# Last layer's near rows: one product of 32-bit one-hots and a 32-bit table, in place of a table in three 16-bit parts

### Which function is being tuned?

```python
head_emb = entity_emb[head]
tail_emb = entity_emb[tail]
rel_emb = relation_emb[relation_type]
ricci = _l2_normalize(tail_emb + rel_emb)
hyper_head = expmap0(head_emb)
hyper_tail = expmap(tail_emb, hyper_head)
hyper_rel = expmap(rel_emb, hyper_head)
res = project(mobius_add(hyper_tail, hyper_rel))
res = logmap(res, hyper_head) + ricci * 1e-07
res = jax.nn.relu(res)
sums = jnp.zeros((n_entities, res.shape[-1]), res.dtype).at[head].add(res)
counts = jnp.zeros((n_entities,), res.dtype).at[head].add(1.0)
return sums / jnp.clip(counts, 1.0, None)[:, None]
```

### What was edited?

The one-hots of the near product become 32-bit instead of 16-bit, and so do the two rows of keys in DRAM that they are made from. The table in SBUF is held once in 32 bits; before, it was three bf16 parts whose sum is the row. So the product of a tile is one matmul instruction on 32-bit operands where it was three on 16-bit ones, and the vector work that split the table into parts goes. The head keys that the second one-hots (sum_hot) are compared with become 16-bit. Some tensors that only earlier layers use are freed before the last layer, which makes room.

```diff
-        row_h, row_k = sb("row_h", [P, 7, P], F16), sb("row_k", [P, 7, P], F16)
+        row_h, row_k = sb("row_h", [P, 7, P], F32), sb("row_k", [P, 7, P], F32)
...
-    K.head_row, K.kind_row = dr("head_row", [7 * P * P], F16), dr("kind_row", [7 * P * P], F16)
+    K.head_row, K.kind_row = dr("head_row", [7 * P * P], F32), dr("kind_row", [7 * P * P], F32)
...
-        K.tail_ids, K.head_keys = sb("tail_ids", [P, S3], I32), sb("head_keys", [P, S3], F32)
+        K.tail_ids, K.head_keys = sb("tail_ids", [P, S3], I32), sb("head_keys", [P, S3], F16)
...
-        table = sb("near_table", [P, SB, 3, PW3], BF16)
+        table = sb("near_table", [P, SB, PW3], F32)
...
-    near_hot = [sb(f"near_hot{r}", [P, GQ, P], F16) for r in range(HOTS)]
+    near_hot = [sb(f"near_hot{r}", [P, GQ, P], F32) for r in range(HOTS)]
...
-                    for n in range(3):
-                        ins = e.matmul(hr[(u * FILLS + g) % 2][:, c:c + PW3], near_hot[u % HOTS][:, k, :], rows[:, bass.ds(at[k] + n * PW3, PW3)], start=n == 0, stop=n == 2)
+                    ins = e.matmul(hr[(u * FILLS + g) % 2][:, c:c + PW3], near_hot[u % HOTS][:, k, :], rows[:, bass.ds(at[k], PW3)], start=True, stop=True)
...
-            for n in range(3):
-                v.tensor_copy(table[0:BN, :, n, 0:RW], ptab[:, :, :]).then_inc(l.sem, l.add(1))
-                settle()
-                if n < 2:
-                    tt(ptab[:, :, :], ptab[:, :, :], table[0:BN, :, n, 0:RW], ALU.subtract)
-                    settle()
+            v.tensor_copy(table[0:BN, :, 0:RW], ptab[:, :, :]).then_inc(l.sem, l.add(1))
...
-                for n in range(3):
-                    v.tensor_copy(table[BN:P, :, n, RW:PW3], r.unsqueeze(1).to_broadcast([NK, SB, RW])).then_inc(l.sem, l.add(1))
-                    settle()
-                    if n < 2:
-                        tt(r, r, table[BN:P, 0, n, RW:PW3], ALU.subtract)
-                        settle()
+                v.tensor_copy(table[BN:P, :, RW:PW3], r.unsqueeze(1).to_broadcast([NK, SB, RW])).then_inc(l.sem, l.add(1))
```

More of the change, by code:

```diff
@@ L452, with keep_common @@
     pass
-def keep_common(nc, st):
+def keep_common(nc, st, early):
     K = Keep()
     sb = lambda n, s, d: st.enter_context(nc.sbuf_tensor(fresh(n), s, d))
+    till3 = lambda n, s, d: early.enter_context(nc.sbuf_tensor(fresh(n), s, d))
     dr = lambda n, s, d: nc.dram_tensor(f"{n}_d", s, d).ap()
-    K.lane_id, K.ident = sb("lane_id", [P, 1], F32), sb("ident", [P, P], F32)
-    K.deg, K.dst_base = sb("degree", [P, NB], F32), sb("dst_base", [P, NB], F32)
-    K.cross, K.has = sb("crossing", [P, NB], F32), sb("has_edges", [P, NB], F32)
+    K.lane_id = sb("lane_id", [P, 1], F32)
     K.col_a, K.col_b, K.col_t = (sb(n, [P, SB], F32) for n in ("col_a", "col_b", "col_t"))
     K.batch = sb("place_batch", [P, 2, 2, BATCH], I32)
+    K.ident = till3("ident", [P, P], F32)
+    K.deg, K.dst_base = till3("degree", [P, NB], F32), till3("dst_base", [P, NB], F32)
+    K.cross, K.has = till3("crossing", [P, NB], F32), till3("has_edges", [P, NB], F32)
     K.dst_row, K.dst_short = dr("dst_row", [EP], F32), dr("dst_short", [EP], I16)
@@ L1937, in vector @@
             for q in range(QN):
-                v.tensor_scalar(K.regs3[32 * q:32 * q + 1, :, 0:GQ], of(at_i, q), 3 * PW3, None, ALU.mult).then_inc(l.sem, l.add(1))
+                v.tensor_scalar(K.regs3[32 * q:32 * q + 1, :, 0:GQ], of(at_i, q), PW3, None, ALU.mult).then_inc(l.sem, l.add(1))
             settle()
@@ L2172, in gpsimd @@
         if hop == 0:
-            e.memset(table[:, :, :, :], 0.0).then_inc(shaped, 1)
+            e.memset(table[:, :, :], 0.0).then_inc(shaped, 1)
         e.wait_ge(tails_stored, 16)
@@ L2208, in tensor @@
         sums = acc[0:BN, :, :].rearrange("p a b -> p (a b)")
-        rows = table[:, :, :, :].rearrange("p b n f -> p (b n f)")
+        rows = table[:, :, :].rearrange("p b f -> p (b f)")
         def near(u):
-            at = load_values(nc, mybir.EngineType.PE, K.regs3[32 * (u % QN):32 * (u % QN) + 1, u // QN, 0:GQ], 0, (SB - 1) * 3 * PW3)
+            at = load_values(nc, mybir.EngineType.PE, K.regs3[32 * (u % QN):32 * (u % QN) + 1, u // QN, 0:GQ], 0, (SB - 1) * PW3)
             e.wait_ge(near_made, u + 1)
@@ L2725, in program @@
     with Scope(nc) as c:
-        K = keep_common(nc, c)
-        early = c.enter_context(Scope(nc))
+        early = ExitStack()
+        K = keep_common(nc, c, early)
         K.zeros = early.enter_context(nc.sbuf_tensor(fresh("zeros"), [P, H * D], F32))
```

### What did one profiled run look like?

One profiled execution on the slowest core, in us unless ns is written; L12 is line 12 of the kernel. 1 busy time (PEld: TensorE's weight loads), 2 busy tenths in 40 slices (PEclk: granted clock), 3 DMA queues, 4 the chain that ended last, 5 costly groups with the idle time before them and its releaser, 6 DMA issues. The chain is left out here.

```text
span 5626.3 us, 75910 instructions
## 1 busy us (share of the span) xinstructions
PE 2918.1 (52%) x18016; PEld 2314.7 (41%) x18017; DVE 3697.0 (66%) x6551; ACT 1758.6 (31%) x5177; POOL 3444.0 (61%) x3376
## 2 busy tenths in 40 slices
PE   4444578725555555363655345546463345555553
PEld 1233356514444444252443234445453234444443
DVE  6445554227777776134143479999998579999987
ACT  0155500001111111100010146565654146555553
POOL 4577145367777775351721577777772677777770
PEclk7655589856666666585867656655565555556555
DMA  3821050047777776400000222222220222222210
GB/s 75 205 79 53 0 144 2 2 123 220 221 217 210 218 219 175 164 9 4 1 7 9 59 50 50 53 46 54 46 46 15 65 50 46 54 46 54 49 38 12
DMA packets 477270, 448.75 MB, mean 80 GB/s; under 512 B 119530, under 2 KB 424109, under 8 KB 476604
## 3 DMA queue, kind: packets, MB, share of 16 engines
q1 hardware_dynamic: 236938, 229.64, 14.5%
q0 software_dynamic: 116768, 136.51, 11.0%
q10 hardware_dynamic: 123282, 79.08, 5.2%
HBM read 307.81 MB, written 137.16 MB: 79 GB/s over the span
## 5 line engine op out<-in xcount | busy, mean ns | idle before, releaser
L2193 POOL DMA_INDIRECT tg<-tab_d,tail_ids x1632 | 1706.7, 1046 | 533.6 <-issue 493.7
L446 POOL DMA_INDIRECT sorted_edges_d<-place_batch x784 | 813.9, 1038 | 864.2 <-DMA place_batch<-place_queue_d 355.3
L2232 PE MATMUL acc<-msg,sum_hot 128*96 128x65 f32 x3264 | 547.0, 366 | 964.0 <-ACT msg L2306 752.3
L2232 PEld LDWEIGHTS acc<-msg,sum_hot 128*96 128x96 f32 x3264 | 529.4, 279 | 980.2 <-issue 980.2
L1522 POOL DMA_INDIRECT xg<-tab_d,src_i x784 | 767.4, 979 | 252.8 <-issue 238.5
L2222 PE MATMUL hr<-near_table,near_hot 128*128 x4896 | 682.4, 269 | 185.8 <-issue 87.6
L2222 PEld LDWEIGHTS hr<-near_table,near_hot 128*128 128x128 f16 x4896 | 499.1, 106 | 370.2 <-issue 271.3
L2281 ACT ACTIVATE pr<-hr 128x396 f32<-128x396 f32 x576 | 277.3, 482 | 595.4 <-PE hr L2222 587.0
L2295 ACT ACTIVATE msg<-tg,coef_b 128x64 f32<-128x64 f32 x1632 | 396.6, 334 | 31.2 <-DVEq L2706 31.2
L1536 PE MATMUL hq<-ex,sameU 128*128 128x128 f32 x1568 | 266.7, 348 | 256.2 <-DVEq L1641 187.4
L2526 DVE TENSOR_REDUCE scal<-prod 128x17 f32<-128x1088 f32 x288 | 370.5, 1287 | 9.8
(11 more groups left out here) (484 smaller groups left out, 5364.3 us busy)
## 6 DMA issues: line engine op xcount, KB each, us to landing
ex<-spread_d SPq DMA_DIRECT2D x112, 448.0 KB
msg_d<-back ACTq DMA_DIRECT2D x112, 448.0 KB
near_hot<-head_row_d SPq DMA_DIRECT2D x96, 408.0 KB
tg<-tab_d,tail_ids POOLq DMA_INDIRECT x1632
spread_d<-zeros ACTq DMA_DIRECT2D x28, 896.0 KB
spread_d<-zeros SPq DMA_DIRECT2D x28, 896.0 KB
idsU<-dst_short_d SPq DMA_DIRECT2D x112, 224.0 KB
pairs_d<-pair_m SPq DMA_DIRECT2D x3, 4800.0 KB
```

Of the source, the lines that this page charges most:

```text
L446: l.eng.indirect_dma_start(K.sorted_edges[:, :], bass.IndirectOffsetOnAxis(ap=K.batch[:, n % 2, 0, k:k + 1], axis=0), K.batch[:, n % 2, 1, ...
L2193: e.indirect_dma_start(tg[:, u % TAILS * GQ + k, :], None, K.tab3, bass.IndirectOffsetOnAxis(ap=K.tail_ids[:, u * GQ + k:u * GQ + k + 1], ...
L2232: ins = e.matmul(sums[:, bass.ds(at[k], D + 1)], sum_hot[u % 2][:, k, :], msg[u % QN][:, k, :], start=False, stop=False, skip_group_check= ...
```

### How long did it take before?

| | |
|---|---|
| median of three runs | 5627.9 us (5618.18 to 5632.68) |
| the profiled execution | 5628.03 us, span 5626.3 us |
| the last layer in it | about 3060 us to the end |
| hop 0, hop 1 (first tail gather) | 3144.4 us, 4379.5 us |
| busy over the span | PE 52%, PEld 41%, DVE 66%, ACT 31%, POOL 61% |
| mean granted TensorE clock | 0.629 of full speed |

### What was expected?

GpSimd's tail gathers were taken to bound the last layer. Longer passes +9 us, splitting delays gone -7 us and larger keys 1 or 2 us summed to +3 us: 5631 us, 8 times in 10 between 5608 and 5657 us.

### What happened to the run time?

The kernel now needs 0.68% more time.

The changed kernel takes 5666.78 us (median of 8 runs, 5660.09 to 5673.91) against 5628.42 us before (8 runs). The ratio is 1.0068, 95% interval 1.0057 to 1.0079: slower by 38 us. The profiled execution has a span of 5661.1 us, 34.8 us more than before's.

What follows compares the result with a forecast made beforehand.

Steps and rivals of the forecast that it cites:

- What sets the pace: Last layer: GpSimd's tail gathers, about 91 us a step, set the pace; VectorE's 2.0 us more vanishes in 5.0 us spare.
- The length of the pass: VectorE's one-hot pass for a quarter: from 780 ns to about 1.29 us, 0.5 us more for each of 96 quarters.
- What a longer pass does to a gather: Gather beside a one-hot pass, 1.09 us against a 0.95 us floor: 0.1 us more, times 88, +9 us.
- the 1 or 2 us allowed for them: Keys of twice the bytes, where they are stored: cost 1 or 2 us more.
- The rival that came true: Each 32-bit pass holds up its gather by its full extra 0.5 us: +44 us, 5669 us; slower overall had chance 0.24.
- The gain from not splitting the table: Splitting passes at a hop's start go; their own time vanishes behind running gathers, but perhaps 7 us of gather delays goes: -7 us.
- the forecast had for them: Hop 0, splitting work with the kinds: about as much saved as the table's 10 us net a hop, vanishing behind gathers.
- TensorE off the path, at 6 to 7 us a quarter: TensorE's near product: 51 records a quarter become 34, 6 to 7 us in place of 7.1, off the path.

### Why was the prediction wrong?

The forecast was no change, 5631 us in a range up to 5657; the kernel took 5666.8 us. The main cause is that a tail gather of GpSimd does not end before the one-hot pass of VectorE beside it has ended. That pass became 0.57 us longer, the gathers that overlap one took 54.6 us more in all, and gathers set the pace.

**What sets the pace: right.** It said that in the last layer GpSimd's tail gathers run almost without a break through each hop, and that VectorE, with about 5 us to spare in a step, absorbs 2 us more of its own work. From 3350 us on, VectorE's one-hot passes grew by 49 us and its wait for tails did not shrink but grew, from 110.3 to 125.2 us. A spare pass of 756 ns added behind each one-hot pass of the kernel before, 72.5 us of work, made it no slower (ratio 0.9972, interval 0.9958 to 0.9985; the tensors moved to make room change nothing by themselves).

**The length of the pass: right within 0.06 us.** 1.29 us was forecast from a long 32-bit instruction, 1.35 us was measured, after 0.78 us. In proportion to its elements that instruction gives 1.24 us, so 1.29 us holds an allowance that no row gave.

**What a longer pass does to a gather: the step that failed.** The forecast allowed 0.1 us more per pass, 9 us in all. Measured is 0.57 us, from 1.09 to 1.66 us, the whole growth of the pass. The reading of 1.09 us against a floor of 0.95 us as "a pass costs 0.14 us" missed what the same timeline held: the gather ended 0.12 us after the pass did. It was long because it waited for the pass's end; with a pass of 0.78 us that wait was nearly hidden in the gather's own time, with 1.35 us none of the growth was. In place of 9 us the gathers beside the passes took 54.6 us more.

**The cause is shown by runs.** Counted over the traces, the gathers that overlap a one-hot pass took 106.8 us before and 161.4 us after, 27.7 us more in hop 0 and 26.9 in hop 1. The two stretches of gathers grew by 24.7 and 16.0 us, 40.7 us together, and the median rose by 38 us. When each 32-bit pass was cut in two instructions of 816 and 753 ns, with everything else of the change left in, the gathers beside them took 1.13 and 1.18 us in place of 1.66, and the ratio to the kernel before went from 1.0068 to 0.9991. With the 32-bit pass slowed to 2919 ns the kernel took 5853.5 us, and with the 16-bit pass of the kernel before slowed to 5151 ns it took 6054.9 us. In each of the two a gather begun ahead of a lone pass ended 0.10 to 0.13 us after it, and the time rose about as much as the gathers' sum did (187 against 192 us, 417 against 439 us). With the keys sent 16 bits wide again and the pass still 1348 ns the ratio was 1.0084 (1.0067 to 1.0100). So the bytes of the keys are not the cause, and the 1 or 2 us allowed for them did not show.

The Trainium skill, in "SBUF — State Buffer", section "A bandwidth-pool intuition that's wrong (but worth ruling out)", states of a DMA whose descriptors GpSimd writes beside a VectorE copy that it is "blocked until DVE-end + ~115 ns". For gathers that had begun ahead of the pass the traces agree, with 0.10 to 0.13 us. For those that began inside it they show 0.81 to 0.83 us, and the long copy of the table, below, held up no gather.

**The rival that came true, and some luck.** The forecast named the case that every pass holds up a gather by its full extra time, and priced it at 5669 us; its other terms, with 44 us in place of 9, add up to 5666. The measured time is as near as that partly by chance, as the gathers paid not 44 but 54.6 us and other gathers fell by 14.2 us.

**The gain from not splitting the table: right.** The forecast had 7 us less in delayed gathers. In the kernel before, two subtractions of the splitting in each hop held up a gather, and so did the conversions of the kinds in hop 0. This is a subtraction and its gather, on the timelines of VectorE and of GpSimd:

```profile
3149.84 2.42 DVE L2346 TENSOR_TENSOR pr<-pr,near_table 96x2178 f32<-96x2178 f32 x1
```

```profile
3150.71 2.37 POOL L2193 DMA_INDIRECT tg<-tab_d,tail_ids  x1 [0.30 <-issue]
```

The gather ends 0.82 us after the subtraction. The six gathers of that kind took 14.1 us, 8.4 over their floor of 0.95 us each; in the changed kernel one of 2.00 us, beside the one copy of the kinds, is left. That is 7.4 us less. The long conversions and copies of the table held up nothing. Five passes of 2.42 us became one in each hop; the kinds' three of 1.32 us became one, less than the forecast had for them. The remaining copy of 2.42 us, on the timelines of VectorE and of GpSimd in the changed kernel:

```profile
3139.16 2.42 DVE L2441 COPY near_table<-pr 96x2178 f32<-96x2178 f32 x1
```

```profile
3140.07 0.95 POOL L2194 DMA_INDIRECT tg<-tab_d,tail_ids  x1 [0.30 <-issue]
3141.33 0.95 POOL L2194 DMA_INDIRECT tg<-tab_d,tail_ids  x1 [0.31 <-issue]
```

**TensorE off the path, at 6 to 7 us a quarter: right in kind.** Its busy time in the near product went from 682.4 us to 544.8 us over 96 quarters, 7.1 to 5.7 us each, and nothing of it reached the end. The forecast's own product, 34 records of 168 ns, gives 5.7 us and not 6 to 7.

**Not in the forecast: other instructions hold gathers too.** 80 gathers begin inside one of VectorE's multiplications of the messages (128x1088 elements) and are lengthened by it. In the kernel before they took 66.3 us over their floor of 0.95 us each, while those beside one-hot passes took 16.5 us over it. In the changed kernel the two groups stand at 64.9 and 70.2 us.

**Open.** Of the 14.2 us by which the other gathers fell, 7.4 us is the splitting. The rest lies mostly in hop 1 and was not pinned down. Which gathers meet VectorE's multiplications of tail rows differs between traces: those that did took 74.7 us before, 71.5 us after, and 96.6 us in the kernel with only the moved tensors and the 16-bit head keys, whose ratio was 0.9999 (0.9990 to 1.0008). The stretch ahead of the first gather was 6.9 us shorter in the one profile. The kernel before with only its last layer's 16-bit pass slowed is the same program up to there, and its first gather came at 3135.4 us in place of 3144.4, so a difference of 6.9 us needs no cause in the change. And the kernel with the spare pass was 0.28% faster than the one before, for no cause that was found.

### What carries over to other kernels?

Where GpSimd issues indirect DMAs back to back and they set the pace, look not only at VectorE's slack but at how far an instruction's end lies behind the natural end of the gather beside it. Compare the two ends on the timelines, not the gather's mean length with its floor: an excess of 0.14 us can be the visible tip of a wait that a longer instruction pays in full. A long pass can be cut into instructions shorter than a gather. Here one of 1.35 us cost 0.71 us of gather time and two of about 0.8 us cost 0.41 us, where the 16-bit pass of 0.78 us had cost 0.14 us. Look first at which VectorE instructions hold gathers at all, for in the kernel before, multiplications of the messages cost four times what the one-hot passes did.

### What did the runs show of the hardware?

- A gather that began about 0.2 us ahead of a lone one-hot pass ended 0.10 to 0.13 us after the pass did, for passes of 0.78, 1.35, 2.87 and 5.11 us, with 16-bit and 32-bit data. A gather that began inside a pass of 0.78 or 1.35 us ended 0.81 to 0.83 us after it (0.81 to 0.91 us with the halves), but for two where a further pass followed at once.
- Between two passes that follow each other at once a gather was let through where they took 0.75 to 1.35 us. With passes of about 3 and 5.2 us it was not: one gather lasted through both, 6.74 and 10.38 us.
- Not every VectorE instruction holds gathers. The table copy of 96x2178 elements, 2.42 us long, left those beside it at 0.95 us. A subtraction of two 32-bit tensors of the same shape and length made its gather 2.37 us, which ended 0.82 us after it.
- The order in which an in-place tensor_scalar over 2176 elements walks its buffer changed it from 1347 to 2919 ns with 32-bit data and from 780 to 5151 ns with 16-bit data. The slow passes held gathers too.
- One 32-bit product of a tile (two records of TensorE) took no more than three 16-bit ones: 5.7 us of busy time for a quarter of 17 tiles against 7.1 us.
